# Post-LN attention and feed-forward block on 8 cores: the first feed-forward product of blocks 2 and 3 from bfloat16 parts

## The chip, the cores and the metric

The kernel runs on all 8 cores of one Trainium2 chip, each core on one of the 8 sequences; the cores exchange nothing. The metric is device time in microseconds (us) of the slowest core, as a median of runs.

## What is computed

Cut to what matters here (everything is float32; x is 8 sequences of 512 tokens by 256 channels):

```python
x = layernorm(x + attention(x))          # a 64-token window, 16 heads, own logits
def ffn(x):                               # W1: 1024 x 256, W2: 256 x 1024
    h = einsum('bsd,fd->bsf', x, ternary(W1)) + b1
    h = gelu(h)                           # exact gelu
    return einsum('bsf,df->bsd', h, ternary(W2)) + b2
def ternary(w):
    scale = max(mean(abs(w)), 1e-8)
    return clip(round(w / scale), -1, 1)  # only -1, 0 and 1
x = layernorm(x + ffn(x))
```

## The kernel before, in words

A core works on its 512 tokens in four blocks of 128 (TB = 4, numbered 0 to 3). For each block, 16 steps (UNITS) make strain differences (DVE L673, POOL L605), a gelu of them (ACT L449) and logits (PE L946). Behind a block's logits come the softmax (L714, L723 or L730, L746, L616, ACT L481), a trip of the weights through memory that skews them (`skew`, L354) and brings them back as bands (`load_band`, L390, four loads a block), transposes of the bands (L969, for block 3 `turn_last_band`, L978), the weighted sum of the values (`weigh_group`, L1001), the projection (L1032, L1038), the first layer norm, and then the feed-forward part.

The feed-forward part of a block b is this chain:

- `turn_tokens` (PE, L1049) transposes the normalised rows `xt` into PSUM; `tokens_turned` (DVE, L790) copies them to `x1T` in SBUF, float32, 128 partitions by 2 chunks of 128 tokens.
- `hidden_bias` (PE, L1060) opens each of the two PSUM banks of the hidden layer with the bias b1, as one bfloat16 product of 512 columns. For blocks 0 to 2 the banks are `sum_ps` (n = 0) and `turn_ps` (n = 1); the transposed tokens stand in `turn_ps` too, so the bias of bank 1 must wait until they are read (`turn_read`). Block 3 has two free banks in `now_ps`, and its biases are laid earlier.
- `hidden` (PE, L1071) adds 8 products of 128x128 by 128 columns to each bank, in float32: stationary `w1`, moving `x1T`. The trace shows each of them as two weight loads and two matmuls, so "x16" there is 8 products.
- `hidden_gelu` (ACT, L492) takes a bank to `hT`.
- `feed_bias` (L1083) and the residual (`feed_out`, L1089: two float32 products of `x1T` with the identity, four matmul records) open the output bank; then 8 float32 products of `hT` with `w2` (L1094) complete it, four when the first gelu is done and four when the second is.
- Statistics (L776 to L780, POOL L620) and the second normalisation (L785) follow, then the store.

`w1` and `w2` were made ternary in place, in float32, by `ternary` (DVE, L695, L697) in pieces up to step 40.

The order of the work on each engine is written out by hand: every engine runs a loop over steps (`STEPS`, 105 of them), and tables name the step at which an operation of block b is issued: `due(step, at)` is true for block b when step is 16 * (b + 1) + at[b]. An engine's instructions run strictly in this order, each behind its semaphore waits. Steps from 64 (ALL) on have no more units: what stands there is the tail of block 2 and all of block 3's end. Before the tail, ACT gets the table of Exp in its place (L524, step 64), and two operations of the logits still follow (tanh, L472, then DVE L714).

Lines that matter: `tokens_turned` L787 to L790, `turn_tokens` L1041 to L1050, `hidden_bias` L1052 to L1062, `hidden` L1064 to L1074, `feed_out` L1085 to L1096, the tensor engine's loop L1163 to L1176, ACT's loop L522 to L524, POOL's set-up L576 to L580, tables L71 and L72.

Of the kernel before, what the change touches and what calls it, by code (L numbers as in the profile page):

```python
# [12 lines left out]
P = 128  # L13
# [20 lines left out]
RUN = W * HPG  # L34
ROW = NH * BAND
HALVED = TB - 2
FC = FF // P
MASKED = -1e30

# [28 lines left out]
NORM_AT = (22, 21, 27, 33)  # L68
TOKENS_AT = (24, 21, 20, 30)
TOKENS_OUT_AT = (23, 22, 31, 34)  # L70
HIDDEN_BIAS_AT = ((25, 23, 20, 23), (25, 23, 21, 22))  # L71
HIDDEN_AT = ((25, 23, 30, 32), (25, 23, 30, 33), (26, 23, 30, 38), (26, 24, 31, 38))  # L72
GELU_AT = ((26, 25, 28, 26), (27, 27, 28, 40))
FEED_BIAS_AT = (26, 25, 31, 26)
FEED_AT = ((26, 26, 35, 39), (26, 27, 37, 39))
# [35 lines left out]
def post_ln_block(nc, xT, x_rows, dispT, strain_pack, diag_pack, small_pack, bias_rows, val_proj, w1T, w2T, out):  # L111
# [3 lines left out]
    with ExitStack() as ctx:  # L115
# [23 lines left out]
        o_sb = sb("o_sb", P, C)  # L139
        oT_sb = sb("oT_sb", P, CC, P)  # L140
        x1T = sb("x1T", P, CC, P)
        hT = sb("hT", P, FC, P)
        stats = sb("stats", P, 2 * TB, 6)
        mv = sb("mv", P, 2 * TB, 2)
# [74 lines left out]
        stat_done, aggr_done = sem("stat_done"), sem("aggr_done")  # L219
        ve_done, rstd_done, norm_done = sem("ve_done"), sem("rstd_done"), sem("norm_done")  # L220
        xt_full, xt_evac = sem("xt_full"), sem("xt_evac")
        h_full, h_gelu = sem("h_full"), sem("h_gelu")
        f2_full = sem("f2_full")
        stored, table_set = sem("stored"), sem("table_set")
# [217 lines left out]
        def _(act):  # L442
# [74 lines left out]
            for step in range(STEPS):  # L517
                if step < ALL:
                    gelu(step)
                if step in ABS_AT:  # L520
                    weight_size(ABS_AT.index(step) // 2, ABS_AT.index(step) % 2)
                if step == ALL:  # L522
                    act.wait_ge(gelu_done, ALL)
                    nc.scalar.activation(warm[:, 0:1], warm[:, 0:1], ACT.Exp).then_inc(table_set, 1)  # L524
                for r in rounds_due(step, TANH_AT):
                    damage_tanh(r)
                if (b := due(step, EXP_AT)) is not None:
                    exponentials(b)
                    if b == TB - 1:
                        for hg in range(HG):  # L530
                            skew(act, b, 1, hg)
                if step == ALL + GELU_SET_AT:
                    act.wait_ge(table_set, 1)
                    nc.scalar.activation(warm[:, 0:1], warm[:, 0:1], ACT.Gelu).then_inc(table_set, 1)
                for j in range(1, HG, 2):
                    if step == ALL + LAST_COPY_AT[j]:
                        last_turned_act(j)
                for n in range(2):
                    if (b := due(step, GELU_AT[n])) is not None:
                        hidden_gelu(b, n)  # L540
# [16 lines left out]
        def _(pool):  # L557
# [18 lines left out]
            for n in range(3):  # L576
                nc.gpsimd.tensor_copy(chunk_row[QUAD * n:QUAD * (n + 1), :],
                                      ident[QUAD * n:QUAD * (n + 1), QUAD * n:QUAD * n + FC]).then_inc(pool_made, 1)
                pool.wait_ge(pool_made, 5 + n)
            nc.gpsimd.memset(ones_bf[:], 1.0).then_inc(pool_made, 1)  # L580

            pool.wait_ge(rows_in, 16)
            nc.gpsimd.tensor_copy(bias_parts[0:QUAD, :], biases[:]).then_inc(parts_made, 1)
# [55 lines left out]
        def _(dve):  # L639
# [147 lines left out]
            def tokens_turned(b):  # L787
                dve.wait_ge(xt_full, b + 1)
                wait(dve, h_full, 2 * b)
                nc.vector.tensor_copy(x1T[:].rearrange("p c t -> p (c t)"), tokens_bank(b)).then_inc(xt_evac, 1)  # L790

            def displacements(b):
                n = 2 if b else 1
# [76 lines left out]
        def _(pe):  # L870
# [170 lines left out]
            def turn_tokens(b):  # L1041
                pe.wait_ge(norm_done, 2 * b + 1)
                if b == TB - 1:
                    pe.wait_ge(pt_act, HG // 2)
                else:
                    pe.wait_ge(*turn_read[-1])
                    turn_read.append((xt_evac, b + 1))
                for c in range(CC):
                    ins = nc.tensor.transpose(tokens_bank(b)[:, c * P:(c + 1) * P], xt[:, b, c * P:(c + 1) * P], ident[:])  # L1049
                ins.then_inc(xt_full, 1)  # L1050

            def hidden_bias(b, n):  # L1052
# [3 lines left out]
                else:  # L1056
# [3 lines left out]
                nc.tensor.matmul(hidden_bank(b, n).rearrange("p (f t) -> p f t", f=4), bias_parts[:, 0:P],  # L1060
                                 chunk_row[:, 4 * n:4 * n + 4].unsqueeze(2).to_broadcast([3 * QUAD, 4, P]),
                                 start=True, stop=False)  # L1062

            def hidden(b, part):  # L1064

# [18 lines left out]

            def feed_out(b, n):  # L1085
                y = feed_bank(b)[:, 0:C]
                if n == 0:
                    for c in range(CC):
                        nc.tensor.matmul(feed_bank(b)[:, c * P:(c + 1) * P], x1T[:, c, :], ident[:], start=False, stop=False)  # L1089
                pe.wait_ge(h_gelu, 2 * b + n + 1)  # L1090
                if b == 0 and n == 0:
                    pe.wait_ge(tern_done, len(TERN_AT))
                for f in range(4 * n, 4 * n + 4):
                    ins = nc.tensor.matmul(y, hT[:, f, :], w2[:, f, :], start=False, stop=(f == FC - 1))  # L1094
                if n:
                    ins.then_inc(f2_full, 1)  # L1096
# [34 lines left out]
            for step in range(STEPS):  # L1131
# [29 lines left out]
                if (b := due(step, TOKENS_AT)) is not None:  # L1161
                    turn_tokens(b)
                for n in range(4):  # L1163
                    if n % 2 == 0 and (b := due(step, HIDDEN_BIAS_AT[n // 2])) is not None:
                        if b == 0 and n == 0:
                            pe.wait_ge(tern_done, len(TERN_AT) // 2)
                            pe.wait_ge(parts_made, 6)
                            pe.wait_ge(pool_made, 8)
                        hidden_bias(b, n // 2)
                    if (b := due(step, HIDDEN_AT[n])) is not None:  # L1170
                        hidden(b, n)
                if (b := due(step, FEED_BIAS_AT)) is not None:
                    feed_bias(b)
                for n in range(2):
# [71 lines left out]
```

## Time and profile before

| | |
|---|---|
| median of 3 runs | 204.0 us (203.6 to 204.9) |
| the profiled execution, its own time | 204.51 us |
| its span, slowest core (core 4) | 202.8 us |
| spans of the 8 cores | 199.9 to 202.8 us |
| busy share PE / DVE / ACT / POOL | 80 / 73 / 74 / 72% |
| chain that ended last: PE / DVE / issue | 36 / 24 / 14% |

The span runs from a core's first instruction to its last; 1.7 us of the profiled execution lie around it. The profile shows the slowest core. PE is the tensor engine's matmuls, PEld its weight loads, DVE the vector engine, ACT the scalar engine, POOL GpSimd, SP the queue that issues most transfers ("SPq" is such an issue). In a timeline row the first number is the start in us from the span's start, the second how long the row's instructions took together; "xN" is their count.

### The profile page before, as it was taken

To read this page: it belongs to the slowest core of one execution; us is meant where nothing else is said; L and a number is where in the kernel's file an instruction comes from. 1 tells how busy PE (TensorE), PEld (TensorE's weight loads), DVE (VectorE), ACT (ScalarE), POOL (GpSimd) and SP (SyncE) were. 2 spreads that over 40 slices of the span, in tenths; PEclk is the share of its full clock that TensorE was granted. 3 is DMA by queue.
4 is the path that set the end of the run, shared out by engine and by line. 5 is a ranking of instruction groups with operands and counts; after the bars stand their busy time and mean duration, and the time that the engine had idled before them with its cause. 6 is when DMAs were issued, how large, how long until landed. Compare 5 with 4: busy or idle time off the path is not lost.

```text
span 202.8 us, 3698 instructions; the slowest of 8 cores (199.9 to 202.8 us)
## 1 busy us (share of the span) xinstructions
PE 163.0 (80%) x1320; PEld 90.5 (45%) x1320; DVE 147.7 (73%) x219; ACT 150.3 (74%) x122; POOL 145.9 (72%) x105
## 2 busy tenths in 40 slices
PE   7929775995769099985899697987699985998891
PEld 7716233322222032341426552442446454996790
DVE  3598899099999968999899449999991676024302
ACT  2369999919895999995989996999999962411020
POOL 6789999399995999999789949999799104001101
PEclk9995899588888856999579999999999999999999
DMA  5899817604599956000000671000046201640000
GB/s 112 219 295 348 210 36 174 113 0 103 128 193 195 207 127 141 0 5 0 3 0 13 162 123 57 0 5 2 0 100 171 70 3 26 142 142 29 0 0 26
DMA packets 16930, 18.66 MB, mean 92 GB/s; under 512 B 1584, under 2 KB 14096, under 8 KB 16912
## 3 DMA queue, kind: packets, MB, share of 16 engines
q1 hardware_dynamic: 16272, 17.85, 37.9%
q10 hardware_dynamic: 640, 0.57, 1.0%
q8 instruction: 10, 0.16, 0.4%
q14 instruction: 8, 0.07, 0.1%
HBM read 12.42 MB, written 5.51 MB: 88 GB/s over the span
## 4 chain that ended last, share of the span: by engine, by line
PE 36%; DVE 24%; issue 14%; DMA 6%; ACT 4%; POOL 4%; SPq 3%; DVEq 1%; POOLq 0%; ACTq 0%
PE lg_ps L946 14%; DVE ring L673 12%; PE sum_ps L1094 5%; DMA now<-features 3%; DMA features<-band 3%; DVE lt_ps L665 2%; POOL ring L605 2%; PE sum_ps L1071 2%; PE turn_ps L1071 2%; DVE now_ps L695 2%; PE turn_ps L969 2%; PE sum_ps L1001 2%; PE now_ps L895 2%; ACT ring L449 2%; PE turn_ps L908 1%
## 5 line engine op out<-in xcount | busy, mean ns | idle before, releaser
L605 POOL TENSOR_TENSOR ring<-past,now 128x896 f32<-128x896 f32 (+7 forms) x64 | 125.3, 2006 | 5.1 <-DMA past<-features 3.6
L449 ACT ACTIVATE ring<-ring,posb 128x2048 f32<-128x2048 f32 (+7 forms) x64 | 117.1, 1894 | 1.7 <-POOL ring L605 1.6
L673 DVE TENSOR_TENSOR ring<-past,now_ps 128x1152 f32<-128x1152 f32 (+7 forms) x64 | 80.3, 1275 | 9.0 <-DMA now<-features 5.3
L946 PE MATMUL lg_ps<-ring,small 128*32 128x512 f32 (+14 forms) x512 | 70.1, 656 | 11.7 <-ACT ring L449 7.9
L946 PEld LDWEIGHTS lg_ps<-ring,small 128*32 128x32 f32 x512 | 13.4, 120 | 41.3 <-issue 18.3
L620 POOL TENSOR_TENSOR rstd<-ve,minus_half 128x1 f32<-128x1 f32 x8 | 4.4, 553 | 32.3 <-DVE ve L780 32.3
L616 POOL TENSOR_TENSOR E_<-logit,mx 128x1024 f32<-128x1024 f32 (+1 forms) x4 | 8.1, 2034 | 14.5 <-DVE mx L735 9.9
L472 ACT ACTIVATE th<-lt_ps,half_bias 128x256 f32<-128x256 f32 x16 | 7.5, 466 | 13.9 <-DVE lt_ps L665 13.9
L1094 PE MATMUL sum_ps<-w,hT 128*128 128x256 f32 x48 | 11.4, 384 | 0.3 <-ACT hT L492 0.3
L665 DVE STREAM_TRANSPOSE lt_ps<-lg_ps 128x512 f32<-128x512 f32 x16 | 11.5, 722 | 0.0
L1094 PEld LDWEIGHTS sum_ps<-w,hT 128*128 128x128 f32 x48 | 8.7, 190 | 2.6 <-ACT hT L492 1.6
L1001 PEld LDWEIGHTS sum_ps<-V,pt_sb 128*64 128x64 f32 x192 | 6.2, 137 | 6.7 <-issue 5.0
L492 ACT ACTIVATE hT<-now_ps 128x512 f32<-128x512 f32 x2 | 1.2, 597 | 10.6 <-PE now_ps L1071 10.6
L895 PE MATMUL now_ps<-shift,group_w 32*128 32x256 f32 (+1 forms) x42 | 7.0, 506 | 2.2 <-DVE ring L673 2.2
L969 PE MATMUL turn_ps<-ident,band 128*128 128x128 f32 x36 | 6.5, 303 | 2.6 <-DVE pt_sb L751 2.4
L776 DVE BATCH_NORM_STATS2 stats<-sum_ps 128x6 f32<-128x256 f32 x6 | 2.5, 424 | 8.3 <-PE sum_ps L1094 7.4
L714 DVE SCALAR_TENSOR_TENSOR logit<-th,lt_ps 128x256 f32<-128x256 f32 x16 | 6.6, 413 | 2.5 <-ACT th L472 2.5
L969 PEld LDWEIGHTS turn_ps<-ident,band 128*128 128x128 f32 x36 | 5.0, 208 | 7.5 <-issue 7.5
L957 PE MATMUL turn_ps<-vp,xp 128*128 128x256 f32 x16 | 6.0, 511 | 2.9 <-DVE V L704 2.9
L1071 PE MATMUL sum_ps<-x1T,w 128*128 128x128 f32 x48 | 6.0, 277 | 1.8 <-DVE x1T L790 1.8
L697 DVE SCALAR_TENSOR_TENSOR w<-w,tern,now_ps 128x384 f32<-128x384 f32 (+1 forms) x12 | 6.8, 570 | 0.4
L1001 PE MATMUL sum_ps<-V,pt_sb 128*64 128x17 f32 x192 | 7.0, 212 | 0.0
(156 smaller groups left out, 214.6 us busy)
## 6 DMA issues: line engine op xcount, KB each, us to landing
band<-band_scratch SPq DMA_DIRECT2D x16, 256.0 KB, 4.2
band_scratch<-E_ SPq DMA_DIRECT2D x4, 512.0 KB, 11.5
past<-features SPq DMA_DIRECT2D x4, 512.0 KB, 11.3
band_scratch<-E_ SPq DMA_DIRECT2D x28, 64.0 KB, 3.2
w<-w1T SPq DMA_DIRECT2D x1, 1024.0 KB, 8.4
w<-w2T SPq DMA_DIRECT2D x1, 1024.0 KB, 13.9
past<-features SPq DMA_DIRECT2D x4, 256.0 KB, 6.6
now<-features SPq DMA_DIRECT2D x4, 224.0 KB, 11.7
```

Of the source, the lines that this page charges most:

```text
L449: nc.scalar.activation(v, v, ACT.Gelu, bias=posb[:, u:u + 1]).then_inc(gelu_done, 1)
L472: nc.scalar.activation(th[:, r % 2, :, :, :].rearrange("p q h w -> p (q h) w"), logits_of(1), ACT.Tanh, bias=half_bias[:], scale=0.5).then ...
L605: nc.gpsimd.tensor_tensor(to, before, at, ALU.subtract).then_inc(diff_pool, 1)
L616: nc.gpsimd.tensor_tensor(weights(q), logit[:, q, :, :], maxima(b, q), ALU.subtract).then_inc(sub_done, 1)
L665: nc.vector.transpose(to, lg_ps[r % 2][:].rearrange("p (h q n) -> p h q n", h=HPG, q=QB)).then_inc(lt_full, 1)
L673: nc.vector.tensor_tensor(to, before, at, ALU.subtract).then_inc(diff_dve, 1)
L895: ins = nc.tensor.matmul(to[:, 2 * i:2 * i + n, :], group_w[quarter(q), i, :], shift[quarter(q), 0:n, UW - 1 + b * P:UW - 1 + (b + 1) * P] ...
L946: ins = nc.tensor.matmul(lg_ps[r % 2][32 * hg:32 * hg + 32, :].rearrange("p (h t) -> p h t", h=HPG)[:, :, lo:P], wlog[:, s, :], ring[:, g ...
L969: ins = nc.tensor.transpose(band_bank(b, n)[:, h * P:(h + 1) * P], band[:, n, :, h], ident[:])
L1001: ins = nc.tensor.matmul(weigh_bank(b)[W * half:W * (half + 1), col:col + VW], turned[:, h, W * half:W * (half + 1)], V1[:, 2 * b + half, ...
L1071: ins = nc.tensor.matmul(h, w1[:, c, f * P:(f + 1) * P], x1T[:, c, :], start=False, stop=(f % 4 == 3 and c == CC - 1))
L1094: ins = nc.tensor.matmul(y, hT[:, f, :], w2[:, f, :], start=False, stop=(f == FC - 1))
```

## The change

For blocks 2 and 3 (`NARROW` = 2 is the first of them) the first feed-forward product is made in bfloat16. The ternary weights are exact in bfloat16; the transposed rows are split into three bfloat16 parts, high, middle and low, which together hold the float32 value.

- ACT makes a bfloat16 copy of all of `w1` (`w1_signs`, 128 partitions by 2048) once, at step 64, behind the load of the Exp table.
- POOL makes a bfloat16 identity (`ident_bf`) at the start.
- `tokens_turned` for these blocks issues four operations in place of one: a copy to the high part, tokens less high to the middle part, the same again to a float32 rest, and rest less middle to the low part. The two in the middle read PSUM, so the bank is free only behind the third.
- `hidden_narrow` is `hidden` in bfloat16: parts 0 and 1 of a block multiply the high part for banks 0 and 1 (8 products each); parts 2 and 3 multiply the middle and the low part (16 products each). That makes 24 products a bank, each one weight load and one matmul.
- The residual of `feed_out` is six bfloat16 products in place of two in float32.
- The bias of bank 1 comes behind part 0 of bank 0 and not ahead of it (block 2 is due at step 78 instead of 69), and waits for the third vector operation.

```diff
+NARROW = TB - 2
-HIDDEN_BIAS_AT = ((25, 23, 20, 23), (25, 23, 21, 22))
-HIDDEN_AT = ((25, 23, 30, 32), (25, 23, 30, 33), (26, 23, 30, 38), (26, 24, 31, 38))
+HIDDEN_BIAS_AT = ((25, 23, 20, 23), (25, 23, 30, 22))
+HIDDEN_AT = ((25, 23, 30, 32), (25, 23, 30, 33), (26, 23, 31, 38), (26, 24, 31, 38))
...
                     nc.scalar.activation(warm[:, 0:1], warm[:, 0:1], ACT.Exp).then_inc(table_set, 1)
+                    act.wait_ge(tern_done, len(TERN_AT))
+                    nc.scalar.copy(w1_signs[:].rearrange("p a b -> p (a b)"),
+                                   w1[:].rearrange("p a b -> p (a b)")).then_inc(signs_made, 1)
...
             nc.gpsimd.memset(ones_bf[:], 1.0).then_inc(pool_made, 1)
+            nc.gpsimd.tensor_copy(ident_bf[:], ident[:]).then_inc(ident_bf_made, 1)
...
+                high, middle, low = (x1_parts[:, n, :, :].rearrange("p c t -> p (c t)") for n in range(3))
+                nc.vector.tensor_copy(high, tokens_bank(b)).then_inc(xt_evac, 1)
+
+                dve.wait_ge(xt_evac, b + 1)
+                nc.vector.tensor_tensor(middle, tokens_bank(b), high, ALU.subtract).then_inc(x1_mid, 1)
+                nc.vector.tensor_tensor(x1_rest[:], tokens_bank(b), high, ALU.subtract).then_inc(x1_step, 1)
+                dve.wait_ge(x1_step, b - NARROW + 1)
+                dve.wait_ge(x1_mid, b - NARROW + 1)
+                nc.vector.tensor_tensor(low, x1_rest[:], middle, ALU.subtract).then_inc(x1_low, 1)
...
-                    turn_read.append((xt_evac, b + 1))
+                    turn_read.append((xt_evac, b + 1) if b < NARROW else (x1_step, b - NARROW + 1))
...
+            def hidden_narrow(b, part):
+
+                n = part % 2
+                pe.wait_ge(signs_made, 1)
+                pe.wait_ge(xt_evac, b + 1)
+                if part >= 2:
+                    pe.wait_ge(x1_mid, b - NARROW + 1)
+                for piece in range(1, 3) if part >= 2 else range(1):
+                    if piece == 2:
+                        pe.wait_ge(x1_low, b - NARROW + 1)
+                    for f in range(4 * n, 4 * n + 4):
+                        h = hidden_bank(b, n)[:, f % 4 * P:(f % 4 + 1) * P]
+                        for c in range(CC):
+                            ins = nc.tensor.matmul(h, w1_signs[:, c, f * P:(f + 1) * P], x1_parts[:, piece, c, :], start=False,
+                                                   stop=(piece == 2 and f % 4 == 3 and c == CC - 1))
+                if part >= 2:
+                    ins.then_inc(h_full, 1)
...
+                if n == 0 and b >= NARROW:
+                    pe.wait_ge(x1_low, b - NARROW + 1)
+                    pe.wait_ge(ident_bf_made, 1)
+                    for piece in range(3):
+                        for c in range(CC):
+                            nc.tensor.matmul(feed_bank(b)[:, c * P:(c + 1) * P], x1_parts[:, piece, c, :], ident_bf[:], start=False, stop=False)
```

How the order of the instructions changes is seen at three places. Names are those of the program without their digits (`x_parts` is `x1_parts`, `w_signs` is `w1_signs`), and "x8" is 8 products.

The tensor engine's order for block 2's feed-forward part, before:

```order
L1049 MATMUL turn_ps<-ident,xt 128x128 x2
L1060 MATMUL sum_ps<-chunk_row,bias_parts 128x512
L1060 MATMUL turn_ps<-chunk_row,bias_parts 128x512
L1071 MATMUL sum_ps<-x1T,w 128x128 x8
L1071 MATMUL turn_ps<-x1T,w 128x128 x8
L1083 MATMUL sum_ps<-bias_parts,ones_bf 128x256
L1089 MATMUL sum_ps<-ident,x1T 128x128 x2
L1094 MATMUL sum_ps<-w,hT 128x256 x8
L978 MATMUL now_ps<-ident,band 128x128 x12
```

and the same place in the changed kernel:

```order
L1071 MATMUL turn_ps<-ident,xt 128x128 x2
L1082 MATMUL sum_ps<-chunk_row,bias_parts 128x512
L1099 MATMUL sum_ps<-x_parts,w_signs 128x128 x8
L1082 MATMUL turn_ps<-chunk_row,bias_parts 128x512
L1099 MATMUL turn_ps<-x_parts,w_signs 128x128 x8
L1099 MATMUL sum_ps<-x_parts,w_signs 128x128 x16
L1099 MATMUL turn_ps<-x_parts,w_signs 128x128 x16
L1123 MATMUL sum_ps<-bias_parts,ones_bf 128x256
L1135 MATMUL sum_ps<-ident_bf,x_parts 128x128 x6
L1140 MATMUL sum_ps<-w,hT 128x256 x8
L1000 MATMUL now_ps<-ident,band 128x128 x12
```

The second bias now has 8 bfloat16 products of bank 0 ahead of it, and 40 behind it; the same feed-forward bias and the bands of block 3 follow as before.

The vector engine's order at block 2's transposed tokens, before:

```order
L785 TENSOR_SCALAR xt<-sum_ps,mv,rstd 128x256
L790 COPY x1T<-turn_ps 128x256
L741 COPY pt_sb<-now_ps 128x512
L776 BN_STATS stats<-sum_ps 128x6
L778 BN_AGGR mv<-stats 128x2
```

and now:

```order
L796 TENSOR_SCALAR xt<-sum_ps,mv,rstd 128x256
L806 CAST x_parts<-turn_ps 128x256
L809 TENSOR_TENSOR x_parts<-turn_ps,x_parts 128x256
L810 TENSOR_TENSOR x_rest<-turn_ps,x_parts 128x256
L813 TENSOR_TENSOR x_parts<-x_rest,x_parts 128x256
L752 COPY pt_sb<-now_ps 128x512
```

Three operations stand between the copy and the next one of block 3, whose input comes from the bands' transposes.

The scalar engine's order at step 64, before:

```order
L472 ACTIVATE th<-lt_ps,half_bias 128x256
L524 ACT_TABLE_LOAD
L524 ACTIVATE warm<-warm 128x1
L472 ACTIVATE th<-lt_ps,half_bias 128x256
L481 ACTIVATE E_<-E_ 128x512 x2
```

and now:

```order
L479 ACTIVATE th<-lt_ps,half_bias 128x256
L531 ACT_TABLE_LOAD
L531 ACTIVATE warm<-warm 128x1
L533 CAST w_signs<-w 128x2048
L479 ACTIVATE th<-lt_ps,half_bias 128x256
L488 ACTIVATE E_<-E_ 128x512 x2
```

The copy of the weights stands ahead of the last tanh of the logits.

## Rows read from the trace of the kernel before

**Rows 1.** Chain of waits in block 2's feed-forward part: start us, us, what.

```profile
172.32 0.43 DVE x1T L790
...
172.81 0.39 PE turn_ps L1060
173.20 1.79 PE sum_ps L1071 x16
174.98 1.79 PE turn_ps L1071 x16
...
176.88 0.45 PE sum_ps L1089 x4
177.33 3.46 PE sum_ps L1094 x16
180.78 1.43 PE now_ps L978 x12
```

**Rows 2.** Timeline of block 3's feed-forward part, the end of the span.

```profile
190.19 0.42 DVE L790 COPY x1T<-lg_ps 128x256 f32<-128x256 f32 x1 [0.53 <-PE lg_ps L1049]
...
190.67 3.84 PE L1071 MATMUL now_ps<-x1T,w 128*128 128x128 f32 x32 [0.52 <-DVE x1T L790]
192.76 0.60 ACT L492 ACTIVATE hT<-now_ps 128x512 f32<-128x512 f32 x1 [9.44 <-PE now_ps L1071]
...
194.34 0.61 PE L1089 MATMUL now_ps<-ident,x1T 128*128 128x128 f32 x4
...
194.79 3.62 PE L1094 MATMUL now_ps<-w,hT 128*128 128x256 f32 x16
```

**Rows 3.** Weight loads by form: busy us, mean ns of one, idle before.

```profile
L1071 PEld LDWEIGHTS now_ps<-x1T,w 128*128 128x128 f32 x32 | 3.6, 192 | 0.8 <-DVE x1T L790 0.8
...
L1001 PEld LDWEIGHTS lt_ps<-V,pt_sb 128*64 128x64 f32 x32 | 1.0, 138 | 0.1
...
L1060 PEld LDWEIGHTS now_ps<-chunk_row,bias_parts 96*128 96x128 bf16 x2 | 0.1, 98 | 0.0
```

**Rows 4.** Timeline, 182 to 185 us: short matmuls, and the two biases of block 3.

```profile
182.62 1.11 PE L1001 MATMUL lt_ps<-V,pt_sb 128*64 128x17 f32 x32
...
184.60 0.61 PE L1060 MATMUL now_ps<-chunk_row,bias_parts 96*128 96x512 bf16 x2
```

**Rows 5.** Timeline of the vector engine, 166 to 169 us.

```profile
167.25 0.41 DVE L714 SCALAR_TENSOR_TENSOR logit<-th,lt_ps 128x256 f32<-128x256 f32 x1
167.86 0.42 DVE L766 COPY oT_sb<-turn_ps 128x256 f32<-128x256 f32 x1 [0.20 <-PE turn_ps L1022]
168.20 0.41 DVE L730 TENSOR_REDUCE mx_part<-logit 128x16 f32<-128x256 f32 x1
```

**Rows 6.** Timeline of the scalar engine, 159 to 176 us.

```profile
159.10 3.89 ACT L449 ACTIVATE ring<-ring,posb 128x2048 f32<-128x2048 f32 x2
...
164.66 0.20 ACT L524 ACTIVATE warm<-warm 128x1 f32<-128x1 f32 x1
166.50 0.47 ACT L472 ACTIVATE th<-lt_ps,half_bias 128x256 f32<-128x256 f32 x1 [1.64 <-DVE lt_ps L665]
...
175.02 0.60 ACT L492 ACTIVATE hT<-sum_ps 128x512 f32<-128x512 f32 x1 [0.32 <-PE sum_ps L1071]
```

**Rows 7.** The tile band, 170 to 186 us: ns min/median/max, first and last start.

```profile
L390 SPq DMA_DIRECT2D band<-band_scratch x4: 320/338/382, 174.6 to 176.1; - x4
L978 PE MATMUL lg_ps<-ident,band x4: 283/283/283, 182.0 to 182.4; 128*128 128x128 f32 x4
...
DMA to landing us min/median/max: 3.7/4.7/5.1
```

**Rows 8.** Timeline of POOL, 4.5 to 15 us.

```profile
10.96 5.01 POOL L605 TENSOR_TENSOR ring<-past,now 128x560 f32<-128x560 f32 x4 [1.53 <-ACT now L467]
```

**Rows 9.** Core 0: timeline of one bank of block 2's hidden product.

```profile
171.16 3.30 PE L1071 MATMUL sum_ps<-x1T,w 128*128 128x128 f32 x16
```

**Rows 10.** Windows of core 0: length, busy PE, PEld, DVE, ACT, POOL, PEclk, DMA share, GB/s.

```profile
173.00:174.00 1.00, 1.00 (x6) 1.00 (x6) 0.00 (x0) 0.00 (x0) 0.00 (x0) 0.50 0.80 92
```

More of the change, by code:

```diff
@@ L141, in post_ln_block @@
         x1T = sb("x1T", P, CC, P)
+        x1_parts = sb("x1_parts", P, 3, CC, P, dtype=BF16)
+        x1_rest = sb("x1_rest", P, CC * P)
+        w1_signs = sb("w1_signs", P, CC, FF, dtype=BF16)
+        ident_bf = sb("ident_bf", P, P, dtype=BF16)
         hT = sb("hT", P, FC, P)
@@ L221, in post_ln_block @@
         xt_full, xt_evac = sem("xt_full"), sem("xt_evac")
+        x1_step, x1_mid, x1_low = sem("x1_step"), sem("x1_mid"), sem("x1_low")
+        ident_bf_made, signs_made = sem("ident_bf_made"), sem("signs_made")
         h_full, h_gelu = sem("h_full"), sem("h_gelu")
@@ L789, in tokens_turned @@
                 wait(dve, h_full, 2 * b)
-                nc.vector.tensor_copy(x1T[:].rearrange("p c t -> p (c t)"), tokens_bank(b)).then_inc(xt_evac, 1)
+                if b < NARROW:
+                    nc.vector.tensor_copy(x1T[:].rearrange("p c t -> p (c t)"), tokens_bank(b)).then_inc(xt_evac, 1)
+                    return
+                high, middle, low = (x1_parts[:, n, :, :].rearrange("p c t -> p (c t)") for n in range(3))
[6 more added lines that the diff above has]
+                nc.vector.tensor_tensor(low, x1_rest[:], middle, ALU.subtract).then_inc(x1_low, 1)
             def displacements(b):
@@ L1086, in feed_out @@
                 y = feed_bank(b)[:, 0:C]
-                if n == 0:
+                if n == 0 and b < NARROW:
                     for c in range(CC):
                         nc.tensor.matmul(feed_bank(b)[:, c * P:(c + 1) * P], x1T[:, c, :], ident[:], start=False, stop=False)
+                if n == 0 and b >= NARROW:
[4 more added lines that the diff above has]
+                            nc.tensor.matmul(feed_bank(b)[:, c * P:(c + 1) * P], x1_parts[:, piece, c, :], ident_bf[:], start=False, stop=False)
                 pe.wait_ge(h_gelu, 2 * b + n + 1)
@@ L1163, in _ @@
                 for n in range(4):
-                    if n % 2 == 0 and (b := due(step, HIDDEN_BIAS_AT[n // 2])) is not None:
+                    for m in range(2):
+                        b = due(step, HIDDEN_BIAS_AT[m])
+                        if b is None or n != m * (2 if b < NARROW else 1):
+                            continue
                         if b == 0 and n == 0:
@@ L1168, in _ @@
                             pe.wait_ge(pool_made, 8)
-                        hidden_bias(b, n // 2)
+                        hidden_bias(b, m)
                     if (b := due(step, HIDDEN_AT[n])) is not None:
-                        hidden(b, n)
+                        (hidden if b < NARROW else hidden_narrow)(b, n)
                 if (b := due(step, FEED_BIAS_AT)) is not None:
```

## Prediction

> **What bounds the kernel now.** I read the spans of the cores first: the slowest takes 202.8 us, and the end of its span is what a change must move. The profiled execution took 204.51 us by itself, 1.7 us of it around the span; the sum below is made against 204.51, which stands 0.5 us above the median of 204.0, so what it gives is taken off the median as it is.
>
> Next the chain of waits, followed from block 2's feed-forward part. From the copy of the transposed tokens at 172.32 to the first transposes of block 3's bands at 180.78 every piece is the tensor engine's: bias, two hidden banks of 1.79 us each, residual 0.45 us, second product 3.46 us [rows 1]. What it saves here comes off the end, if nothing else is late. The timeline of block 3 shows the same chain once more, alone at the end of the span: copy at 190.19, 32 hidden matmul records from 190.67 (two banks, 3.58 us by the 1.79 us of rows 1), residual at 194.34, second product at 194.79 [rows 2]. Both stretches are bound by the tensor engine's float32 products, and only these two are touched by the change. Blocks 0 and 1 stay as they were.
>
> **The price of one bfloat16 pair.** Everything hangs on how often a weight load and a matmul of 128x128 by 128 columns can follow each other in bfloat16; call it g. No row of before shows such a stream. Bounds:
> - The columns alone: two bias products of 512 bfloat16 columns take 0.61 us together and one takes 0.39 [rows 1, 4], so 0.22 us for 512 columns, 0.055 for 128. A float32 bank has 16 records in 1.79 us, 0.112 each [rows 1]; if each record streams its columns twice, one streaming is 0.056. For a single streaming 0.053 is my low end, a little below both.
> - The weight load: a bfloat16 load of 128 columns is recorded with 98 ns, a float32 one with 192, and one of 64 float32 columns with 138 [rows 3]. Of the last kind, 32 pairs with 17 columns each take 1.11 us with the trailing matmul's record, 31 ns a pair once the lag of the last is off [rows 4]. So a load lies beside the matmul ahead of it, and its recorded time isn't its spacing. Taken twice for 128 columns this gives 0.062. If loads were not hidden at all, the pair would take the 98 ns of its load's record: 0.098.
>
> I take 0.056, because the load's record is half of float32's, which is hidden already behind 0.112 us records.
>
> **The sum.** *Block 2.* Before, 4.56 us lie between the copy's start at 172.32 and the residual at 176.88 [rows 1]: copy and its signal 0.49, bias with its lag 0.39, two banks 3.58, feed-forward bias 0.11. Now the second bias needs the third vector operation. A copy and a two-input operation on 128x256 with a PSUM source take 0.42 and 0.41 us, and an independent successor starts 0.34 us after its forerunner, a dependent one 0.05 after its end [rows 5]. So the copy runs to 0.42, middle starts at 0.47, rest at 0.81 and ends at 1.23, the tensor engine sees it at 1.28; low runs from 1.28 to 1.70. The 8 products of the high part (8 x 0.056 = 0.45) start at 0.48 and are done at 0.93: the engine waits 0.35 us, a new wait. From 1.28 on: bias 0.39, 40 products, feed-forward bias 0.11, so the residual starts at 1.78 + 40g = 4.02. Saved: 2.78 - 40g = 0.54 us. Queued behind the waiting bias are all 40 products and through them the gelu, but they have nothing to do earlier. The low part (1.75 with its signal) is needed only after bias and 16 more products, at 2.4: hidden.
>
> The feed-forward bias also waits until gelu 0 has read its bank. That bank is now full after bias and 24 products instead of after the first 8: 1.28 + 0.22 + 1.34 = 2.84, plus the 0.2 us lag to the gelu seen before (bank ready by 174.8, gelu at 175.02) and 0.60 for the gelu [rows 6]: read at 3.7, where the engine arrives at 3.74. So no wait, but also no more to gain in this block with a smaller g.
>
> *Block 3.* Both biases are laid earlier. 48 products from 0.48 on; the middle part is there at 0.94 and needed at 0.48 + 16g = 1.38, the low at 1.75 and needed at 1.82. Saved: 3.58 - 48g = 0.89 us. Gelu 0 starts where it did (24 products are 1.34 us after the first 8 of bank 1, 1.79 in all), gelu 1 and the output follow 0.9 us earlier.
>
> *Residual*, twice: 0.45 - 6g = 0.11 us each.
>
> Together 2.78 + 3.58 + 0.90 - 100g = 7.26 - 100g. At 0.056 that is 1.66 us; at 0.053 it is 1.9, at 0.062 it is 1.1, and nothing is left at 0.073.
>
> *The weights' copy on ACT.* ACT did 128x2048 in 1.95 us (3.89 for two) [rows 6]; I take 1.9. It starts at 164.86 and ends at 166.76; the last tanh started at 166.50, so it ends at 167.25 instead of 166.97. The vector operation on it started at 167.25 only, and the one that matters next (the partial maximum) at 168.20, behind another operation [rows 5]. So the idle time of 1.64 us and the vector engine's queue hide it. If the copy took 2.4 us, 0.3 us would go onto the chain, through maximum, softmax and both blocks. I take 0.05 for this and the added waits on semaphores.
>
> *The identity on POOL* (some 0.3 us) lies ahead of a wait: POOL is idle 1.53 us before its first strain operation at 10.96 [rows 8]. Nothing.
>
> *What is late next.* Block 3's band loads are issued at 174.6 to 176.1 and take 3.7 to 5.1 us: the last is in by about 181.2, and its transposes started at 182.0 [rows 7]. They would move up to 181.3. So 0.65 us fit ahead of the loads, hardly more. Behind the bands the path is the tensor engine's again.
>
> *The vector operations* could take 0.3 or 0.55 us each with a bfloat16 result; this moves the 0.35 us wait by some 0.2 us either way.
>
> Total: 1.66 - 0.05 = 1.6 us, so 202.9 for the profiled execution and **202.4 us** for the median, 0.8% faster. One per cent is 2.0 us, about what a measurement of this kernel tells from no change.
>
> **Rivals.**
> 1. *Loads partly uncovered.* If pairs come at 0.080, halfway between 0.062 and 0.098, the sum is -0.74: slower by 0.7 us, 204.8. For it: each product now has its own full-width load with only 128 columns beside it, where float32 had twice the streaming. Against it: 31 ns a pair in rows 4. The Trainium skill, TensorE: Matmul & The Clock Gate, Back-to-back issue gap, has about 81 ns for a stream of such pairs with 128 columns; with that the sum is -0.8. No row of before decides it.
> 2. *Loads not covered, slower.* At 0.098 a pair [rows 3] the sum is -2.5 us: 206.5, slower by 1.2%. The place is the hidden stream of both blocks; it costs from g = 0.073 on, and over one per cent from 0.093. The float32 rows speak against it: their 192 ns loads follow at 112 ns. The same page, LDWEIGHTS, has columns / 1.2 as the ns of a load, 107 for 128 columns; a stream bound by that would lose 3.4 us.
> 3. *The clock.* Core 0 ran part of block 2 at a granted clock of 0.50, the 1.2 GHz level, after the engine had been nearly idle; one bank took 3.30 us there where core 4 took 1.79 [rows 1, 9, 10]. The added wait of 0.35 us and the shorter streams could bring this to the slowest core: some 1.6 us lost of the 1.6 gained, 204.0. Against it: core 4 waited about as long before block 2, and the matmuls that keep the engine busy before block 3 stay.
> 4. *Something late takes part of it*: the tanh 0.3 us late, or the bands by 0.2. Then 202.9.
>
> **How the numbers follow.** Forecast 0.70; rival 1 0.10; rival 2 0.06; rival 3 0.08; rival 4 0.06. Faster by over 1% needs 0.4 us more than the forecast, which only g near 0.053 with quick vector operations, or a lucky median, gives: 0.17, out of the forecast's 0.70. Within 1%: the other 0.53 and rivals 1, 3 and 4, 0.77. Slower by over 1%: rival 2, 0.06. The range runs from 201.6 (2.1 us saved and 0.3 of scatter) to 204.5, which takes in rival 3 and part of rival 1.
>
> **What would show it.** Right: a hidden bank's 24 records in block 3 spaced by 0.055 to 0.058 us, residual 0.8 to 1.0 us sooner behind the copy in block 3 and about 0.5 in block 2; a wait of some 0.35 us before the second bias of block 2 ended by the vector engine's rest; the last partial maximum where it was. Wrong: records spaced by 0.07 or more; an idle tensor engine before the bands' transposes or before the feed-forward bias; a granted clock of 0.50 on the slowest core in the last 30 us.

## The result, and the profile after

The changed kernel takes 203.23 us against 204.74 us before (medians of 22 runs each): ratio 0.9932, 95% interval 0.9906 to 0.9958. That is 1.4 us less, 0.9 to 1.9: inside the class "within 1%", and near the 1.6 us forecast. The ratio leaves out executions in a second, slower state (3 of the changed kernel's 22), while the medians count them, so it is not quite their quotient. The forecast of 202.4 us was taken off a median of 204.0 from 3 runs; the kernel before took 204.74 in the 22 beside the changed one, and against that figure the same 1.6 us make 203.1.

The first profiled execution of the changed kernel took 205.84 us, with two cores (3 and 7) that ran part of the end at a lower clock; so its undisturbed cores are read here, and those of two more profiles of the same kernel. Two of its cores:

```profile
core 4: 202.1 us, clock 0.922
...
core 7: 204.0 us, clock 0.883
```

The timeline of block 2's feed-forward part on core 7 of the second profile of the changed kernel, beside [rows 1]:

```profile
169.42 0.42 DVE L805 CAST x_parts<-turn_ps 128x256 bf16<-128x256 f32 x1 [0.53 <-PE turn_ps L1071]
169.88 0.42 DVE L808 TENSOR_TENSOR x_parts<-turn_ps,x_parts 128x256 bf16<-128x256 f32 x1
...
169.99 0.61 PE L1099 MATMUL sum_ps<-x_parts,w_signs 128*128 128x128 bf16 x8 [0.39 <-DVE x_parts L805]
170.22 0.41 DVE L809 TENSOR_TENSOR x_rest<-turn_ps,x_parts 128x256 f32<-128x256 f32 x1
...
170.68 0.10 PEld L1082 LDWEIGHTS turn_ps<-chunk_row,bias_parts 96*128 96x128 bf16 x1 [0.27 <-DVE x_rest L809]
170.69 0.39 PE L1082 MATMUL turn_ps<-chunk_row,bias_parts 96*128 96x512 bf16 x1
...
172.25 1.06 PE L1099 MATMUL turn_ps<-x_parts,w_signs 128*128 128x128 bf16 x16
172.46 0.60 ACT L499 ACTIVATE hT<-sum_ps 128x512 f32<-128x512 f32 x1 [0.69 <-PE sum_ps L1099]
...
173.26 0.50 PE L1135 MATMUL sum_ps<-ident_bf,x_parts 128*128 128x128 bf16 x6
...
173.60 3.67 PE L1140 MATMUL sum_ps<-w,hT 128*128 128x256 f32 x16
...
177.11 1.59 PE L1000 MATMUL now_ps<-ident,band 128*128 128x128 f32 x12
```

Read from the copy's start at 169.42: the second bias comes 1.27 us later, released by the third vector operation, as forecast (1.28). The residual starts at 3.84 (before, by the same kind of row, 4.39), the second product at 4.18 (4.84), the bands at 7.69 (8.29). The new wait is there, but shorter than the 0.35 us forecast: the load of the second bias shows 0.27 us of idle time ahead of it. 0.60 us is saved up to the bands. Block 3 on the same core, beside [rows 2]:

```profile
186.67 0.42 DVE L805 CAST x_parts<-lg_ps 128x256 bf16<-128x256 f32 x1 [0.53 <-PE lg_ps L1071]
...
187.24 2.84 PE L1099 MATMUL now_ps<-x_parts,w_signs 128*128 128x128 bf16 x48 [0.61 <-DVE x_parts L805]
...
189.22 0.60 ACT L499 ACTIVATE hT<-now_ps 128x512 f32<-128x512 f32 x1 [9.42 <-PE now_ps L1099]
189.86 0.38 PEld L1135 LDWEIGHTS now_ps<-ident_bf,x_parts 128*128 128x128 bf16 x6
189.91 0.50 PE L1135 MATMUL now_ps<-ident_bf,x_parts 128*128 128x128 bf16 x6
...
190.25 3.67 PE L1140 MATMUL now_ps<-w,hT 128*128 128x256 f32 x16
```

From the copy to the residual 3.24 us where it was 4.15, to the second product 3.58 where it was 4.60. The instructions of the new product by form (ns min/median/max of one):

```profile
L1099 PEld LDWEIGHTS now_ps<-x_parts,w_signs x48: 95/98/98, 187.2 to 189.8; 128*128 128x128 bf16 x48
L1099 PE MATMUL now_ps<-x_parts,w_signs x48: 216/219/219, 187.2 to 189.9; 128*128 128x128 bf16 x48
```

48 pairs start within 3.24 - 0.57 = 2.67 us, 0.056 us each: a weight load recorded with 98 ns (a bias load has the same in [rows 3]) adds nothing to that spacing.

**Where the rest went.** The table further down counts all 8 cores of a profile. On an undisturbed core the part from block 2's copy to the end took 30.3 us before and 28.75 now, so 1.6 us less. Not every core is undisturbed. On core 4 of the first profile the bands came late:

```profile
181.03 1.46 PE L1000 MATMUL now_ps<-ident,band 128*128 128x128 f32 x8 [1.80 <-DMA band<-band_scratch]
```

and the windows of that core (length, busy PE, PEld, DVE, ACT, POOL, PEclk, DMA share, GB/s) show a tensor engine that is nearly empty for 2 us, with the DMA engines little used in the first of them (0.22) and busy in the second (0.89):

```profile
179.00:180.00 1.00, 0.23 (x2) 0.04 (x1) 0.73 (x2) 0.00 (x0) 0.00 (x0) 1.00 0.22 70
180.00:181.00 1.00, 0.00 (x0) 0.00 (x0) 0.63 (x3) 0.00 (x0) 0.22 (x1) 1.00 0.89 330
```

Its four band loads were issued from 2.9 to 5.1 us behind the copy and took up to 6.3 us to land:

```profile
L397 SPq DMA_DIRECT2D band<-band_scratch x4: 338/360/384, 173.8 to 176.0; - x4
DMA to landing us min/median/max: 4.2/6.0/6.3
```

On core 4 before, the same loads were issued from 2.3 to 3.8 us behind the copy and landed within 5.1 us [rows 7]. So they were both issued later and slower to land; why is not shown.

On core 7 of the same profile the clock was low twice, in block 2's hidden product and again in the matmuls that keep the engine busy ahead of block 3:

```profile
174.79 1.91 PE L1099 MATMUL sum_ps<-x_parts,w_signs 128*128 128x128 bf16 x16
...
189.46 2.80 PE L1150 MATMUL lt_ps<-ident,ones 128*128 128x128 f32 x16
```

At full clock these rows take 1.06 and 1.95 us.

### The profile page after: what moved, and what is told of

It reads as the page before. It is cut to its first block, busy times and chain, and to the rows that moved or that the text cites. A ratio compares the mean times of both kernels' runs of the same rounds, so it can differ in the third digit from the quotient of the medians.

```text
span 204.0 us, 3790 instructions; the slowest of 8 cores (198.4 to 204.0 us)
## 1 busy us (share of the span) xinstructions
PE 165.5 (81%) x1356; PEld 92.7 (45%) x1356; DVE 150.1 (74%) x225; ACT 151.9 (74%) x123; POOL 146.2 (72%) x106
## 4 chain that ended last, share of the span: by engine, by line
PE 37%; DVE 25%; issue 13%; DMA 5%; ACT 4%; POOL 4%; SPq 3%; DVEq 1%; POOLq 0%; ACTq 0%
PE lg_ps L968 14%; DVE ring L684 12%; PE sum_ps L1140 4%; DMA now<-features 3%; DVE lt_ps L676 2%; POOL ring L616 2%; PE sum_ps L1111 2%; DVE now_ps L706 2%; DMA features<-band 2%; PE turn_ps L991 2%; PE sum_ps L1023 2%; PE now_ps L917 2%; ACT ring L456 2%; PE sum_ps L1060 1%; SPq L414 1%
## 5 line engine op out<-in xcount | busy, mean ns | idle before, releaser
L968 PE MATMUL lg_ps<-ring,small 128*32 128x512 f32 (+14 forms) x512 | 70.9, 662 | 10.4 <-ACT ring L456 6.7
L676 DVE STREAM_TRANSPOSE lt_ps<-lg_ps 128x512 f32<-128x512 f32 x16 | 11.5, 721 | 0.0
L979 PE MATMUL turn_ps<-vp,xp 128*128 128x256 f32 x16 | 5.5, 472 | 3.1 <-DVE V L715 3.1
L917 PE MATMUL now_ps<-shift,group_w 32*128 32x256 f32 (+1 forms) x42 | 6.3, 454 | 2.0 <-DVE ring L684 2.0
## 6 DMA issues: line engine op xcount, KB each, us to landing
band_scratch<-E_ SPq DMA_DIRECT2D x4, 512.0 KB, 11.5
now<-features SPq DMA_DIRECT2D x4, 224.0 KB, 11.5
```

The lines of the kernel that those rows point to most:

```text
L676: nc.vector.transpose(to, lg_ps[r % 2][:].rearrange("p (h q n) -> p h q n", h=HPG, q=QB)).then_inc(lt_full, 1)
L917: ins = nc.tensor.matmul(to[:, 2 * i:2 * i + n, :], group_w[quarter(q), i, :], shift[quarter(q), 0:n, UW - 1 + b * P:UW - 1 + (b + 1) * P] ...
L968: ins = nc.tensor.matmul(lg_ps[r % 2][32 * hg:32 * hg + 32, :].rearrange("p (h t) -> p h t", h=HPG)[:, :, lo:P], wlog[:, s, :], ring[:, g ...
```

## The experiments

The theory: every 128-column bfloat16 pair costs 0.056 us where the tensor engine sets the pace, block 2 pays a wait for the vector engine on top, and what is missing from the sum is lost to late band loads and to the clock. The rivals: the gain comes from elsewhere, the copies on ACT and POOL cost something, the changed order delays the loads, the disturbances belong to certain cores. All ratios are to the kernel before on the same chip.

**Block 3 alone** (block 2's tables go back to their steps of before).

```diff
-NARROW = TB - 2
+NARROW = TB - 1
...
-HIDDEN_BIAS_AT = ((25, 23, 20, 23), (25, 23, 30, 22))
-HIDDEN_AT = ((25, 23, 30, 32), (25, 23, 30, 33), (26, 23, 31, 38), (26, 24, 31, 38))
+HIDDEN_BIAS_AT = ((25, 23, 20, 23), (25, 23, 21, 22))
+HIDDEN_AT = ((25, 23, 30, 32), (25, 23, 30, 33), (26, 23, 30, 38), (26, 24, 31, 38))
```

> Only block 3 has the bfloat16 product; block 2 is as before. Theory (every 128-column bfloat16 pair costs 0.056 us and nothing else moves): from the copy in block 3 to its residual 3.25 us instead of 4.16, to its second product 3.58 instead of 4.60; 1.0 us less than before on every core, ratio 0.995. Rival (the gain seen comes mostly from block 2): under 0.4 us, ratio 0.998 or more.

Ratio 0.9971 (0.9942 to 1.0001), so 0.6 us less, 0 to 1.2. The residual starts 3.25 us behind the copy and the second product 3.58 on all eight cores, and the end comes 11.5 us behind the copy instead of 12.5. The interval of the time holds the full 1.0 us of the theory and doesn't exclude the rival's 0.4; the eight cores' stretches do exclude it. Two of the eight waited 0.7 and 0.8 us for bands here, although block 2 was as before:

```profile
L397 SPq DMA_DIRECT2D band<-band_scratch x4: 320/338/379, 172.9 to 174.5; - x4
DMA to landing us min/median/max: 4.4/5.8/6.0
```

(core 3 of this run).

**Block 2 alone**, on the changed kernel; the other lines that choose by block are changed in the same way.

```diff
-                if b < NARROW:
+                if b != NARROW:
...
-                        (hidden if b < NARROW else hidden_narrow)(b, n)
+                        (hidden if b != NARROW else hidden_narrow)(b, n)
```

> Only block 2 has the bfloat16 product. Theory: from the copy to the first band transpose of block 3 7.7 us instead of 8.3 on every core, but some cores then wait for their band loads, so that the time gains between 0.2 and 0.6 us, ratio 0.997 to 0.999. Rival (the band loads always catch up): no gain at all, and the tensor engine waits for bands on most cores. Rival 2 (the changed order delays the loads): band loads are issued later behind the copy than the 1.1 to 2.5 us of before, on every core.

Ratio 1.001 (0.9975 to 1.0044): no gain that can be measured, where 0.2 to 0.6 us was expected; the interval still holds the 0.2 to 0.5. The bands' transposes begin at 7.69 on six cores, as forecast, at 9.3 on the two at the lower clock; two cores then wait 0.6 and 1.6 us for bands, not most of them as the first rival had it, and the two with the low clock lose another 1.0 us behind the bands. First band loads are issued 1.06 to 2.90 us behind the copy (1.07 to 2.48 before, 1.12 to 2.62 with the copies alone, 1.26 to 2.86 with block 3 alone). The ranges cover each other, so rival 2 falls: the order doesn't delay the loads, the tensor engine is only earlier.

**The copies alone**, on the kernel before (declarations left out).

```diff
+                    act.wait_ge(tern_done, len(TERN_AT))
+                    nc.scalar.copy(w1_signs[:].rearrange("p a b -> p (a b)"),
+                                   w1[:].rearrange("p a b -> p (a b)")).then_inc(signs_made, 1)
...
+            nc.gpsimd.tensor_copy(ident_bf[:], ident[:]).then_inc(ident_bf_made, 1)
```

> The kernel before plus only the bfloat16 copy of the weights on the scalar engine and the bfloat16 identity on POOL, which nothing reads. Theory (both hidden): copy 1.9 us, the last tanh 0.2 to 0.3 us later behind it, partial maximum where it was, ratio 1.000. Rival (the copy stands on the chain of maximum and softmax): 0.2 to 0.3 us slower, ratio 1.001 to 1.0015, and every stage behind it later against the last transpose of the logits.

Ratio 1.0006 (0.9974 to 1.0038). Its scalar and vector engine's timeline on core 0:

```profile
162.44 1.88 ACT L529 CAST w_signs<-w 128x2048 bf16<-128x2048 f32 x1
164.23 0.47 ACT L475 ACTIVATE th<-lt_ps,half_bias 128x256 f32<-128x256 f32 x1
```

```profile
163.42 0.72 DVE L672 STREAM_TRANSPOSE lt_ps<-lg_ps 128x512 f32<-128x512 f32 x1
164.91 0.41 DVE L721 SCALAR_TENSOR_TENSOR logit<-th,lt_ps 128x256 f32<-128x256 f32 x1
165.53 0.42 DVE L773 COPY oT_sb<-turn_ps 128x256 f32<-128x256 f32 x1 [0.20 <-PE turn_ps L1029]
165.87 0.41 DVE L737 TENSOR_REDUCE mx_part<-logit 128x16 f32<-128x256 f32 x1
```

Before, core 4, the transpose that ends the logits' way to the vector engine ran here:

```profile
165.74 0.72 DVE L665 STREAM_TRANSPOSE lt_ps<-lg_ps 128x512 f32<-128x512 f32 x1
```

From this transpose's start to the operation on the tanh it is 1.51 us there and 1.49 here; to the partial maximum, with [rows 5], 2.46 and 2.45. On all eight cores of both, and of the changed kernel, the second distance is 2.45 or 2.46. So the tanh that stands behind the copy delays nothing on the chain: the copy is hidden.

**The changed kernel again**, unchanged, twice (the second time in the last group).

> The changed kernel once more, for a second profile of eight cores. Theory (waits for bands and a halved clock fall on some cores by chance): two to four of eight cores wait over 0.3 us for a band load or run block 2 at the lower clock, not the same ones as in the first profile; ratio 0.993. Rival (they belong to certain cores): cores 4 and 5 wait for bands and cores 3 and 7 have the lower clock again.

> The changed kernel beside the three others. Theory: ratio 0.993; one or two cores of eight at the lower clock in block 2, two to four that wait over 0.3 us for bands. Rival (the first profiles were unusual): neither.

0.9933 (0.989 to 0.9976) and 0.9928 (0.9902 to 0.9955), with the first result three times the same. The waits for bands fell on cores 2, 4, 5, then 0, 4, 5, then none; the lower clock in block 2 on cores 3, 7, then 3, then 1, 4, 5. They move between cores. The third profile missed what was expected in both points: no core waited for bands, where two to four should have, and three had the lower clock, where one or two should have.

**Two parts in place of three** (the low part is left out of the hidden product).

```diff
-                for piece in range(1, 3) if part >= 2 else range(1):
+                for piece in range(1, 2) if part >= 2 else range(1):
...
-                                                   stop=(piece == 2 and f % 4 == 3 and c == CC - 1))
+                                                   stop=(piece == 1 and f % 4 == 3 and c == CC - 1))
```

> The changed kernel without the 8 products a bank with the low part in blocks 2 and 3 (the residual keeps all three parts), so the result lacks the low part in the hidden layer. Theory (each pair costs 0.056 us where the tensor engine sets the pace): 16 products fewer make 0.89 us less from the copy to the residual in block 3, 2.36 instead of 3.25. In block 2 the feed-forward bias must wait for the first gelu, so less than 0.89 comes off there: the residual not before about 3.5 us behind the copy instead of 3.85. Rival (the pairs are bound by their weight loads only at the start of a stream, or by the waits between parts): block 3 loses clearly less or more than 0.89. In time about 0.9 us less than the changed kernel, and bands are waited for on most cores.

Ratio 0.9907 (0.9871 to 0.9942), from four runs; this neither shows nor excludes the 0.9 us less than the changed kernel that was expected. Core 5, the feed-forward bias of block 2, and block 3:

```profile
172.72 0.10 PEld L1123 LDWEIGHTS sum_ps<-bias_parts,ones_bf 96*128 96x128 bf16 x1 [0.41 <-ACT hT L499]
...
186.25 0.42 DVE L805 CAST x_parts<-lg_ps 128x256 bf16<-128x256 f32 x1 [0.53 <-PE lg_ps L1071]
...
188.61 0.50 PE L1135 MATMUL now_ps<-ident_bf,x_parts 128*128 128x128 bf16 x6
```

Copy to residual 2.36 against 3.25: 0.89 us for 16 pairs, 0.0556 each, to the digit the theory. In block 2 the residual came at 3.37, only 0.48 sooner, since the first gelu then held the feed-forward bias (the 0.41 us in its row); I had put it at 3.5 or later. Only one core waited for bands, not most: that expectation missed.

**The rest first.** PSUM is free after two vector operations.

```diff
-                nc.vector.tensor_tensor(middle, tokens_bank(b), high, ALU.subtract).then_inc(x1_mid, 1)
                 nc.vector.tensor_tensor(x1_rest[:], tokens_bank(b), high, ALU.subtract).then_inc(x1_step, 1)
                 dve.wait_ge(x1_step, b - NARROW + 1)
+                nc.vector.tensor_copy(middle, x1_rest[:]).then_inc(x1_mid, 1)
```

> The changed kernel, but the vector engine makes the float32 rest directly behind the high part and takes the middle part as a copy of the rest, so PSUM is free after two operations and not three. Theory (the wait before block 2's second bias is the third operation): the bias starts 0.94 us behind the copy instead of 1.27, the first band transpose 7.35 instead of 7.69 on a core at full clock; block 3 unchanged at 3.25. In time 0.1 to 0.3 us less than the changed kernel, since more cores wait for bands. Rival (the first gelu holds the feed-forward bias): the transposes of the bands at 7.6 or later though the bias comes earlier.

> The kernel with the rest taken first, once more, beside the changed kernel on the same chip. Theory: 0.27 us less than the changed kernel up to the bands' transposes, of which a second fall of the granted clock behind them (0.95 us, on 5 of 8 cores in its first profile) takes some back: ratio 0.991 to 0.993. Rival (its first ratio of 0.989 was no scatter): 0.989.

The vector and tensor engines on core 4:

```profile
168.63 0.42 DVE L805 CAST x_parts<-turn_ps 128x256 bf16<-128x256 f32 x1 [0.53 <-PE turn_ps L1071]
169.09 0.42 DVE L808 TENSOR_TENSOR x_rest<-turn_ps,x_parts 128x256 f32<-128x256 f32 x1
...
169.54 0.29 DVE L810 CAST x_parts<-x_rest 128x256 bf16<-128x256 f32 x1
169.59 0.10 PEld L1082 LDWEIGHTS turn_ps<-chunk_row,bias_parts 96*128 96x128 bf16 x1
```

The load of the second bias comes 0.96 us behind the copy, no longer with idle time ahead of it, and the bands begin at 7.42, 0.27 us earlier: the wait of 0.27 us was the third operation. (7.35 was expected, from the 0.35 us of the prediction; the rival, 7.6 or later, falls.) In time it gave 0.989 (0.9837 to 0.9943) and then, beside the changed kernel's 0.9928, 0.994 (0.9913 to 0.9968). So the 0.27 us don't show. In its first profile five of eight cores ran the stretch behind the bands at the lower clock (8.5 us instead of 7.6 from the values' sum to the next copy), in the second one did.

**Matmuls whose result nothing reads, in the idle stretch ahead of block 2's tokens**, on the changed kernel and on the one before; then with the rest first, and with three more behind block 3's biases.

```diff
+            def fill_gap(n):
+                pe.wait_ge(pt_evac, HG * (TB - 1))
+                for _ in range(n):
+                    nc.tensor.matmul(now_ps[:, 2 * HPG, :], ones[:], ident[:], start=True, stop=True)
...
                 if (b := due(step, TOKENS_AT)) is not None:
+                    if b == TB - 2:
+                        fill_gap(7)
                     turn_tokens(b)
```

and, for the last of them alone,

```diff
                 if (b := due(step, TURN_ATTN_AT)) is not None:
+                    if b == TB - 1:
+                        fill_gap(3)
                     turn_attention(b)
```

> The changed kernel plus 7 float32 matmuls of 128 columns into a free bank, whose result nothing reads, on the tensor engine just ahead of the transposes of block 2's tokens, where it is idle for 1.9 us. Theory (the fall of the granted clock in block 2, and the second one before block 3, come from that idle stretch): no core has a clock of 0.50 between 168 and 195 us, no core takes 5.4 us from copy to residual in block 2; the median is 0.5 to 1 us under that of the changed kernel, ratio 0.990. Rival (the fall comes from elsewhere, or another core is the slowest anyway through its waits for bands and through the first 100 us): one or two cores of eight still fall, or none does and the ratio stays at 0.993.

> The kernel before plus the same 7 matmuls. Theory: as above, no core at the lower clock in block 2, where 1 of 8 was in the kernel before; ratio 0.997. Rival (the lower clock hardly ever falls on the slowest core of the kernel before): ratio 1.000.

> The rest first, and the 7 unread matmuls ahead of block 2's tokens. Theory (the second fall comes from the stretch behind the bands, which lies elsewhere): no fall in block 2, but the lower clock between 180 and 188 us on two or more cores of eight; ratio as with the rest first alone. Rival (the 7 matmuls also keep off the second fall, as they did in the changed kernel): none.

> The same, plus 3 unread float32 matmuls of 128 columns between the biases of block 3 and the transposes of its attention rows, where the tensor engine is idle for 0.8 us. Theory (the second fall comes from this thin stretch): no core has the lower clock between 180 and 190 us, from the values' sum to the copy in block 3 takes 7.6 us on all cores; 0.3 to 0.5 us less than with one fill, ratio 0.989. Rival (3 matmuls are too few): falls on two or more cores.

Windows of a core of the changed kernel without the fill (core 4 of the third profile), and of one with it (core 3). The seventh figure is the granted clock; 1.00 is 2.4 GHz and 0.50 is 1.2 GHz:

```profile
167.00:169.00 2.00, 0.08 (x1) 0.00 (x0) 1.23 (x5) 1.26 (x2) 1.38 (x2) 1.00 0.13 30
169.00:171.00 2.00, 1.49 (x12) 0.91 (x13) 1.44 (x4) 0.43 (x1) 0.00 (x0) 0.89 0.81 201
171.00:173.00 2.00, 2.00 (x19) 1.83 (x18) 0.17 (x1) 0.85 (x1) 0.00 (x0) 0.50 0.28 81
```

```profile
167.00:169.00 2.00, 1.22 (x12) 0.73 (x11) 1.43 (x4) 0.10 (x1) 0.00 (x0) 1.00 0.75 188
169.00:171.00 2.00, 1.91 (x32) 1.71 (x30) 0.59 (x2) 1.29 (x2) 0.00 (x0) 1.00 0.55 123
171.00:173.00 2.00, 2.00 (x27) 1.92 (x25) 0.00 (x0) 1.28 (x3) 0.00 (x0) 1.00 0.88 128
```

With the 7 matmuls the clock stayed at 2.4 GHz through block 2's feed-forward part on all 32 cores of four profiles; without them it fell to 1.2 on 14 of 80. So the fall in block 2 comes from the idle stretch ahead of it. But the times didn't follow: 0.9949 (0.992 to 0.9977) for the changed kernel with the fill, 0.9988 (0.9965 to 1.0012) for the one before with it, 0.9931 (0.99 to 0.9963) with the rest first, 0.9921 (0.989 to 0.9952) with both fills. So my expectation of 0.990 for the changed kernel with the fill fell, and its rival held: no core at the lower clock, and no gain. The 0.997 for the kernel before with the fill and its rival's 1.000 both lie in that interval, and the 0.989 for both fills lies at the edge of its own. One reason is seen in the cores: block 2's copy starts anywhere from 167.3 to 171.8 us on the eight cores of the kernel before with the fill, and the slowest core is the one where it starts last, as it is in the changed kernel with the fill. This spread of 4.4 us arises ahead of everything that is changed here, and is larger than the 1.6 us that a fall costs. The three matmuls behind block 3's biases have a price too: from the values' sum to the next copy it is 7.73 us on all eight cores, where 7.56 is the rule without them.

All profiles, by core. "Copy to bands" runs from block 2's copy to the first band transpose at full clock, "copy to end" from block 3's copy to the end of the span. The last three columns count, of 8 cores, the ones at the lower clock in block 2, the ones at the lower clock between the bands and block 3's copy, and the ones whose last band transposes came over 0.3 us late for want of bands:

| kernel | ratio | copy to bands | copy to end | clock, block 2 | clock, behind bands | bands late |
|---|---|---|---|---|---|---|
| before | | 8.29 | 12.4 to 12.6 | 1 | 0 | 0 |
| changed, three profiles | 0.993 | 7.69 | 11.5 | 2, 1, 3 | 2, 0, 0 | 3, 3, 0 |
| block 3 alone | 0.997 | 8.29 | 11.5 | 1 | 0 | 2 |
| block 2 alone | 1.001 | 7.69 | 12.5 | 2 | 2 | 2 |
| copies alone | 1.001 | 8.29 | 12.5 | 2 | 0 | 0 |
| two parts | 0.991 | 7.21 | 10.7 | 1 | 4 | 1 |
| rest first, two profiles | 0.989, 0.994 | 7.42 | 11.5 | 0, 1 | 5, 1 | 0, 2 |
| before, filled | 0.999 | 8.29 | 12.5 | 0 | 0 | 0 |
| changed, filled | 0.995 | 7.69 | 11.5 | 0 | 0 | 1 |
| rest first, filled | 0.993 | 7.42 | 11.5 | 0 | 3 | 2 |
| rest first, both fills | 0.992 | 7.42 | 11.5 | 0 | 0 | 3 |

The clock behind the bands never fell with block 2 as before (0 of 32 cores), and on 17 of 80 with a shorter block 2. The 17 are spread unevenly, over six of ten profiles, and a profile's cores may not be independent, so the link is likely but not shown. Three more matmuls there took it from 3 of 8 to 0 of 8, which is too few profiles to call shown.

## Why the prediction was right, and where not

- *The pair.* 0.056 us forecast, 0.056 measured, and 0.89 us for 16 of them when they are left out. Rivals 1 and 2 fall, on every core of every profile. The trace disagrees here with the 81 ns a pair of the Trainium skill, TensorE: Matmul & The Clock Gate, Back-to-back issue gap. The formula that the Trainium skill has in that section for a matmul without the load's share, columns / 2.4 + 2.5 ns, gives 55.8, and that is what the stream with loads shows. Of the load itself, columns / 1.2 in the Trainium skill, same page, LDWEIGHTS, gives 107 ns where the record has 98; the stream is bound by neither.
- *Block 3.* 0.89 us and 0.11 for the residual forecast; 0.91 and 0.11 found.
- *Block 2.* 0.54 and 0.11 forecast; 0.55 and 0.11 found, with the wait ended at 1.27 instead of 1.28. The wait's length was off, 0.27 us instead of 0.35: the first pairs start later than forecast, at 0.54 and not at 0.48 by their loads. This costs nothing, since its end alone counts. Not in the sum: the second product, float32 and untouched, took 3.51 us up to the bands in the changed kernel and 3.45 before, and the stretch from block 3's second product to the end grew by about 0.05 us. Together 0.1 us against the 0.05 that I had set aside (for the copy on ACT and the added semaphore waits, whose cost doesn't show), so 1.57 us on an undisturbed core, where 1.6 stood.
- *The copy on ACT*: 1.88 us for 1.9, hidden. *The identity*: no cost that can be measured.
- *What is late next: the step that missed.* From one core of one profile I gave the band loads 0.65 us of room, and a case with late bands 0.2 us and a chance of 0.06. But 6 of 24 cores of the changed kernel waited over 0.3 us, up to 2.3, as did 2 of 32 with block 2 as before. Only on the other cores is block 2's 0.6 us kept. More cores of the same profile would not have told it: from the landing of the last load to its transposes all eight cores of that profile have 0.7 to 2.3 us of room, and the one that was read has the least. With block 3 alone, where block 2 is as before, five of eight cores have 0.1 us or less. So the room changes from one execution to the next.
- *Rival 3, the clock.* Its fall in block 2 can't be laid to the change (6 of 24 cores, against 4 of 24 in the kernel before, block 3 alone and copies alone). A second fall behind the bands is new, costs 1.0 us where it comes, and I had not foreseen its place.
- *The signs.* The signs named for being right came, and so did two of those named for being wrong: a tensor engine idle for want of bands (6 of 24 cores), and a granted clock of 0.50 in the last 30 us on the slowest core, in the first two profiles of the changed kernel. That the time still came out near the forecast is in part luck: these losses fall on cores by chance, and the slowest core is often another one.
- Against the forecast of 1.6 us the measured 1.4 has room for these losses, but 1.6 also lies in its interval. How much of the 0.2 is bands and how much clock stays open: block 2 alone changed the time by -0.5 to +0.9 us, the changed kernel 0.4% more than block 3 alone, and the intervals overlap.

## What to carry to other kernels

A float32 product of 128x128 by 128 columns costs two records of 0.112 us; where one operand is exact in bfloat16, three exact bfloat16 parts of the other cost 3 x 0.056: a quarter is gained, less the splitting, and only where the tensor engine alone sets the pace. Order the splitting so that the operation which frees PSUM, or which the next matmul needs, comes first (0.27 us here up to the bands, too little to be seen in the time). Where a stage is shortened ahead of a transfer, read that transfer's issue and landing in several profiles, not on all cores of one alone: its spread from one execution to the next was larger than the gain.

## What the runs showed of the hardware, unexpected

- A bfloat16 weight load of the full 128 columns, recorded with 98 ns, hides completely beside matmuls that start every 56 ns; the record's length is not its spacing.
- A copy from float32 to bfloat16 of 128x256 from SBUF took the vector engine 0.29 us, where the operations on PSUM took 0.41 or 0.42, whatever their result's type, and the subtraction of two operands in SBUF 0.43.
- The granted clock fell behind the bands only in kernels whose block 2 had become shorter (17 of 80 cores, 0 of 32 otherwise), with the same instructions there. That the earlier time of the stretch brings the fall is likely, not shown. One fall cost 1.0 us there and 0.8 to 1.6 us in block 2.
- Keeping the clock up in block 2 on all cores did not measurably move the median of the slowest core's time, 0.9988 (0.9965 to 1.0012).
- With the same loads in the same kernel, the last of four 256 KB band loads landed up to 4.1 us behind its issue on one core and up to 6.3 us on another (core 7 of the third profile of the changed kernel, core 4 of the first).
